# State sums of a selective-scan layer: accumulated TensorE transposes in place of fp32 identity matmuls, for seven of eight chunks

**Profile.** One profiled execution on the slowest core, in us unless ns is written; L12 is line 12 of the kernel. 1 busy time (PEld: TensorE's weight loads), 2 busy tenths in 40 slices (PEclk: granted clock), 3 DMA queues, 4 the chain that ended last, 5 costly groups with the idle time before them and its releaser, 6 DMA issues.

```text
span 187.0 us, 3198 instructions; the slowest of 8 cores (181.1 to 187.0 us)
## 1 busy us (share of the span) xinstructions
PE 163.2 (87%) x1131; PEld 145.7 (78%) x1131; DVE 114.2 (61%) x240; ACT 111.8 (60%) x312; POOL 117.4 (63%) x89
## 2 busy tenths in 40 slices
PE   5399999356998877787789999999999999999994
PEld 5299899356987656566566998989999898978893
DVE  2328555799999999999947044343324324174563
ACT  2336698246676776668851574968477484954230
POOL 5001335594977767667299458598979969649120
PEclk9999999955899999999999999999999999999999
DMA  4899955999999999600001001978593960000001
GB/s 68 235 338 322 360 127 142 329 202 299 314 351 317 361 330 368 289 2 5 0 0 63 4 0 42 307 328 298 174 363 128 384 228 5 0 0 0 0 5 56
DMA packets 7054, 33.38 MB, mean 179 GB/s; under 512 B 925, under 2 KB 1597, under 8 KB 4350
## 3 DMA queue, kind: packets, MB, share of 16 engines
q1 hardware_dynamic: 7038, 33.18, 53.8%
HBM read 32.89 MB, written 0.28 MB: 177 GB/s over the span
## 4 chain that ended last, share of the span: by engine, by line
PE 51%; issue 20%; DVE 12%; DMA 9%; POOL 3%; ACT 1%; SPq 1%; DVEq 0%; POOLq 0%
PE bank L1013 19%; PE bank L1005 5%; PE bank L1007 5%; PE bank L1006 5%; DVE ch L799 4%; DMA bbc<-bc_rows 4%; PE bank L1171 4%; DMA w_big<-in_w_x_in 4%; DVE bank L788 3%; PE bank L1180 2%; PE bank L1129 2%; POOL dbu L361 1%; PE bank L1041 1%; POOL dbu L375 1%; DMA bc_rows<-ssm 1%
## 5 line engine op out<-in xcount | busy, mean ns | idle before, releaser
L524 ACT ACTIVATE bank<-bank,na 128x127 f32<-128x127 f32 x124 | 34.4, 342 | 19.2 <-DVE bank L771 19.1
L1129 PEld LDWEIGHTS bank<-ch,ident 128*128 128x128 f32 x256 | 30.6, 191 | 15.3 <-DVE ch L799 14.8
L1129 PE MATMUL bank<-ch,ident 128*128 128x128 f32 x256 | 34.3, 281 | 9.0 <-DVE ch L799 9.0
L389 POOL TENSOR_TENSOR w_big_lo<-w_big,wd_hi 128x2048 fp32r<-128x2048 f32 (+1 forms) x9 | 36.9, 4097 | 8.4 <-ACT wd_hi L590 8.4
L375 POOL TENSOR_TENSOR dbu<-dtu,bbc 128x1024 f32<-128x1024 f32 x14 | 33.1, 2372 | 9.6 <-DVE bank L788 7.1
L788 DVE TENSOR_TENSOR_SCAN bank<-bank,dbu 128x512 f32<-128x512 f32 x32 | 38.9, 1216 | 0.0
L1013 PEld LDWEIGHTS bank<-xt,wq_sb 128*128 128x128 f32 x256 | 29.8, 192 | 0.6
L1013 PE MATMUL bank<-xt,wq_sb 128*128 128x128 f32 x256 | 30.0, 275 | 0.0
L582 ACT ACTIVATE pr<-sm,nmx 128x128 f32<-128x128 f32 x32 | 12.5, 390 | 16.0 <-DVE nmx L868 16.0
L799 DVE TENSOR_TENSOR ch<-bank,cbc 128x512 f32<-128x512 f32 x32 | 21.7, 680 | 0.0
L1013 PE MATMUL bank<-ctx_sb,w_kv 128*128 128x128 f32 x64 | 11.2, 351 | 6.2 <-DVE conv L734 4.7
(11 more groups left out here) (158 smaller groups left out, 303.2 us busy)
## 6 DMA issues: line engine op xcount, KB each, us to landing
w_big<-in_w_d SPq DMA_DIRECT2D x8, 1024.0 KB, 13.5
wq_sb<-in_w_q SPq DMA_DIRECT2D x8, 1024.0 KB, 17.0
w_big<-in_w_x_in SPq DMA_DIRECT2D x4, 512.0 KB, 8.2
w_big<-in_w_gate SPq DMA_DIRECT2D x4, 512.0 KB, 12.7
wo_sb<-in_w_out SPq DMA_DIRECT2D x1, 2048.0 KB, 18.5
w_kv<-in_w_v SPq DMA_DIRECT2D x1, 2048.0 KB, 28.2
w_kv<-in_w_k SPq DMA_DIRECT2D x1, 1024.0 KB, 16.7
w_kv<-in_w_k SPq DMA_DIRECT2D x2, 512.0 KB, 9.1
```

The lines of the kernel that those rows point to most:

```text
L389: nc.gpsimd.tensor_tensor(wd_lo[:, s, heads], wd_sb[:, s, heads], wd_hi[:, g % WD_HI_SLOTS, heads].bitcast(F32), ALU.subtract).then_inc(wd ...
L524: last = act(bank[q % 4][:, SEQ * n + 1:SEQ * (n + 1)], source, ACT.Exp, scale=na[:, c, PART * j + n:PART * j + n + 1])
L1129: ins = mm(to, ident[:, :], ch[:, q % CH_SLOTS, SEQ * n:SEQ * (n + 1)], start=False, stop=q % PARTS == PARTS - 1 and n == PART - 1)
```

**Starting point.**

| | us |
|---|---|
| time, median of 3 runs (lowest to highest) | 190.83 (190.63 to 190.83) |
| span of the profiled execution, slowest of 8 cores | 187.0 |
| spans of the eight cores | 181.1 to 187.0 |
| PE / PEld busy | 163.2 / 145.7 |
| DVE busy | 114.2 |
| ACT busy | 111.8 |
| POOL busy | 117.4 |
| mean granted clock, slowest core | 0.973 |

**Task.**

```python
# x: (8, 128, 512). The first layer, per batch row: L = 128 tokens, D_IN = 1024 channels, N = 16 states
def step(state, inp):
    dt_t, B_t, C_t, u_t = inp
    dA = jnp.exp(dt_t[..., None] * A)
    state = state * dA + (dt_t * u_t)[..., None] * B_t[:, None, :]
    y = jnp.einsum('bdn,bn->bd', state, C_t)          # sum over the 16 states
    return (state, y)
_, ys = jax.lax.scan(step, init, xs)
y = ys.transpose(1, 0, 2) + x * D
y = y * jax.nn.silu(gate)
return y @ W_out.T
...
x = x + _L0_attn_ref(_layernorm(x), ...)              # the layer above
x = x + _L0_xattn_ref(_layernorm(x), ctx, ctx, ...)   # 32 query heads, 8 key/value heads
x = x + _L0_ffn_ref(_layernorm(x), ...)               # 64 low-rank experts, top 16
```

**Patch.** The sums of chunks 0 to 6 are no longer matmuls with the identity as weights, but transposes: each 128x128 piece of ud and ch is loaded as the weights, the identity streams through, and the transposed pieces accumulate in PSUM (is_transpose). The sum is then tokens x channels. ScalarE copies it to SBUF (turned_copy), and TensorE transposes it back into columns 128 to 255 of the same bank (turn_back, behind the sums of the second step of the next chunk). The gate reads it there; it now stands in VectorE's program in the fourth step of the next chunk, for every chunk but the last. The projection of a chunk stands behind the sums of the third step of the next chunk; that now holds for chunk 6 too, whose projection stood behind all sums of chunk 7. Chunk 7 keeps its fp32 matmuls.

```diff
@@ -140,6 +140,7 @@
                       for k in range(2))
             u1_less = sb("u1_less", [P, UNIT * SEQ], sc)
             y = sb("y", [P, 2, SEQ], sc)
+            y_turned = sb("y_turned", [P, 2, P], sc)
 
         with ExitStack() as sc:
             q_sb = sb("q_sb", [P, 2, HPG, SEQ], sc)
@@ -535,6 +537,11 @@
                 eng.wait_ge(v_full, k + 1)
                 act(v_hi[:, G // 2 * k:G // 2 * (k + 1), :].rearrange("p g t -> p (g t)"), v_bank[k],
                     ACT.Copy).then_inc(v_hi_ok, 1)
+
+            def turned_copy(c):
+
+                eng.wait_ge(ch_free, PARTS * (c + 1))
+                act(y_turned[:, c % 2, :], y_bank[c % 2][:, 0:P], ACT.Copy).then_inc(yt_ok, 1)
 
             for stage in range(3):
                 sigmoid(0, stage)
@@ -563,6 +570,8 @@
                     keys_copy(0)
                 if q == 6:
                     keys_copy(1)
+                if q >= 2 * PARTS - 1 and q % PARTS == PARTS - 1:
+                    turned_copy(q // PARTS - 1)
                 if q == STEPS - PARTS:
 
                     act(ctx_hi[:, :, :], ctx_sb[:, :, :], ACT.Copy).then_inc(ctx_hi_ok, 1)
@@ -803,11 +812,15 @@
             def gated(c):
 
 
-                eng.wait_ge(ch_free, PARTS * (c + 1))
+                if c < NC - 1:
+                    eng.wait_ge(y_full, c + 1)
+                else:
+                    eng.wait_ge(ch_free, STEPS)
                 eng.wait_ge(sg_ok, c // UNIT + 1)
                 if c >= 2:
                     eng.wait_ge(y_free, c - 1)
-                nc.vector.tensor_tensor(y[:, c % 2, :], y_bank[c % 2][:, 0:SEQ], sg[:, c, :], ALU.mult).then_inc(y_ok, 1)
+                at = slice(P, P + SEQ) if c < NC - 1 else slice(0, SEQ)
+                nc.vector.tensor_tensor(y[:, c % 2, :], y_bank[c % 2][:, at], sg[:, c, :], ALU.mult).then_inc(y_ok, 1)
 
             softplus_one(0)
             softplus_err(0)
@@ -841,9 +854,7 @@
                 if 2 <= q < STEPS - 2:
                     zero_first(q + 2)
 
-                if q == 2 * PARTS:
-                    gated(0)
-                if 2 * PARTS < q < 4 * PARTS and q % PARTS == 3 or q > 4 * PARTS and q % PARTS == 2:
+                if 2 * PARTS - 1 <= q and q % PARTS == PARTS - 1:
                     gated(q // PARTS - 1)
                 if q:
                     times_c(q - 1)
@@ -1122,15 +1133,29 @@
                 else:
                     eng.wait_ge(y_ok, c - 1)
                 to = y_bank[c % 2][:, 0:SEQ]
-                mm(to, ident[:, :], ud[:, c, :], start=True, stop=False)
+                turned = c < NC - 1
+
+                def add(part, first, last):
+                    if turned:
+
+                        return mm(to, part, ident[:, :], start=first, stop=last, is_transpose=True)
+                    return mm(to, ident[:, :], part, start=first, stop=last)
+
+                add(ud[:, c, :], True, False)
                 for q in range(PARTS * c, PARTS * (c + 1)):
                     eng.wait_ge(ch_full, q + 1)
+                    last = q % PARTS == PARTS - 1
                     for n in range(PART):
-                        ins = mm(to, ident[:, :], ch[:, q % CH_SLOTS, SEQ * n:SEQ * (n + 1)], start=False,
-                                 stop=q % PARTS == PARTS - 1 and n == PART - 1)
+                        ins = add(ch[:, q % CH_SLOTS, SEQ * n:SEQ * (n + 1)], False, last and n == PART - 1)
                     ins.then_inc(ch_free, 1)
-                    if 0 < c < NC - 1 and q % PARTS == PARTS - 2:
+                    if c and q % PARTS == 1:
+                        turn_back(c - 1)
+                    if c and q % PARTS == 2:
                         out_part(c - 1)
+
+            def turn_back(c):
+                eng.wait_ge(yt_ok, c + 1)
+                nc.tensor.transpose(y_bank[c % 2][:, P:P + SEQ], y_turned[:, c % 2, :], ident[:, :]).then_inc(y_full, 1)
 
             def out_part(c):
                 if c == 0:
@@ -1145,7 +1170,6 @@
                 project_keys(k)
             for c in range(NC):
                 state_sums(c)
-            out_part(NC - 2)
             out_part(NC - 1)
 
             project_values(0, range(KT))
```

More of the change, by code:

```diff
@@ L200, in bass_decoder @@
                              "ch_free", "y_ok", "o_full", "y_free"))
+        yt_ok, y_full = sem("yt_ok"), sem("y_full")
         k_full, k_ok, v_full, v_hi_ok, v_ok, ctx_hi_ok, ctx_ok, wv_hi_ok, wv_ok = (sem(n) for n in (
```

**Outcome.** Run time went up by 1.0%.

| | before | after |
|---|---|---|
| time, median (lowest to highest), us | 190.46 (188.74 to 191.61) | 191.93 (191.02 to 193.8) |
| ratio to before, 95% interval | | 1.0100 (1.0073 to 1.0127) |
| span of the slowest core, us | 187.0 | 190.2 |
| mean granted clock of that core | 0.973 | 0.910 |

In this comparison the changed kernel is about 1 per cent slower; a second one, told under the experiments, gave 1.0021 (0.9971 to 1.0071). The ratios in this document leave disturbed runs out, so a ratio can differ from that of two medians.

What follows compares the result with a forecast made beforehand. VectorE was taken to set the pace, so lighter TensorE work saves nothing. Losses of 1.2 us at full clock, plus about 1 us at the gate and 0 to 3 us in the tail if the clock falls: likeliest 193.0 us, range 191.2 to 195.6.

Steps and rivals of the forecast that it cites:

- the likeliest case of 193.0: Whole kernel: 193.0 us forecast as likeliest, range 191.2 to 195.6; chance of slower 0.78, same 0.10, faster 0.12.
- 1.2 us at full clock: Chunk 0, chunk 6's gate and its projection: about 0.3, 0.3 and 0.6 us lost together if the clock holds.
- VectorE sets the pace, and halving TensorE's work saves nothing.: Scan stage, about 49 to 95 us: TensorE's 9.0 us idle before sums ends with VectorE's products; lighter sums save nothing.
- TensorE may lose its clock: Emptier TensorE, chance 0.65: chunk 7's fp32 records then start at 1.2 GHz, at twice the price.
- The body keeps its pace apart from 0.3 us at chunk 0.: Chunks 0 to 6: copies and turns fit idle time; only chunk 0's late turned sum costs perhaps 0.3 us.
- Chunk 6's projection ahead of step 31's sums costs 0.6 us.: End of scan stage: projection between sums of steps 30 and 31 adds 0.94 us, less about 0.3: +0.6 us.
- The gate of chunk 6 is delayed by about 0.3 us.: Its gate follows the turn, behind step 29's eight records, and delays step 30's products by about 0.3 us.
- At half clock the gate loses 1 us more and the tail up to 3.: If the clock falls: steps 28 and 29 delay the gate about 1 us more; rest of tail adds 0 to 3.

**Why the prediction came out as it did.**

The time, 191.93 us against 190.46 before, lies in the range of 191.2 to 195.6 and on the slower side, as forecast; the likeliest case of 193.0 was 1.1 us too high. Several of the steps to it were wrong, and the main cost arose where the prediction had put almost none, so that the range held is partly luck. Of its 1.2 us at full clock, 0.9 stood at the end of the scan stage; from the 29th of the 32 scans to the end the kernel lost only 0.24 us (99.55 against 99.31), and the larger part came from the gates ahead of it, of which the prediction had put those of chunks 1 to 5 at nothing.

The main cause is VectorE waiting at the gate for a sum that TensorE turns too late. In the kernel before, the stretch from the eighth scan to the end takes 137.01 to 137.16 us on all cores; in the changed kernel 137.60 to 138.45, 0.8 to 1.0 us more in the mean. Of that, 0.6 us arises between the eighth scan and the 29th, at the gates of chunks 0 to 5 (38.33 and 38.41 us in two profiles, 37.76 before); with a full step put between turn and gate nothing was lost there (37.57, with one gate of 0.2 us fewer in the stretch). With that step, transposes in six chunks alone and the end of the stage as before, the kernel took 1.0002 of the time before (0.9975 to 1.003), at a mean clock of 0.917 to 0.945, and on the five cores that waited for no turned sum the stretch took 137.05 to 137.12 us. So neither the transposes nor the lower clock showed a price of its own. The clock is not the only reason for a late sum: with the new places of gates and projection alone and fp32 sums, chunk 0's gate, now one step earlier, lost 1.0 to 1.5 us on four of eight cores, and the kernel took 1.005 of the time before (1.0013 to 1.0087).

- "VectorE sets the pace, and halving TensorE's work saves nothing." Right. The 112 pieces became 112 records instead of 224, and TensorE's idle time before them, ended by VectorE's products, grew to 14.1 us. No stretch ahead of the residual became shorter.

- "TensorE may lose its clock" (chance 0.65). Right: the mean clock of the slowest core fell from 0.973 to 0.910, in swings between 1.00 and 0.50 inside the scan stage. With three fp32 matmuls added in each step of chunks 1 to 6 it stayed at 1.00 from 48 us on, on core 5. The Trainium skill, "TensorE: Matmul & The Clock Gate", Part 4, says that a transpose does not count as busy in the same way as a matmul. The traces agree, at 0.50 with transposes and 1.00 with the matmuls added, but they do not single it out, for TensorE also has fewer records to run.

- "The body keeps its pace apart from 0.3 us at chunk 0." This step failed. Chunk 0 lost 0.2 to 0.3 us in the mean, as said, but the gates of chunks 1 to 5 lost another 0.3 to 0.4. The prediction put the price of the low clock in the last chunk alone, and took it that copies and turns cost nothing because they fit into idle time; it did not ask when the gate needs them. At full clock the turn ends 0.24 us ahead of the gate; at half clock the four pieces and the turn take 0.60 us longer, and the gate is held by 0.37. Four profiles with these places of turn and gate hold 160 gates of chunks 1 to 5: where the turn's record took 0.37 to 0.42 us (half clock), 31 of 33 steps were held, 2.23 us in the mean (1.94 is a gate's step without a wait); where it took 0.34 or less, 9 of 127, 1.95 us in the mean. With the added matmuls none of the 32 gates of chunks 2 to 5 was held.

- "Chunk 6's projection ahead of step 31's sums costs 0.6 us." The size was right, the path wrong. (A projection takes 1.02 us at full clock; the 0.94 was half of a row in which the second one waits for its gate.) The residual comes 3.91 us after VectorE's last product instead of 3.27, yet the stretch behind it shrinks from 88.25 to 87.51. The layer norm's output xn, which VectorE writes, did not end before GpSimd had split the value weights (w_kv_r, a rounded and a remaining part): it ended 0.46 to 0.48 us after the split on all sixteen cores of the first profiles of the two kernels. So there was slack ahead of it, which the prediction overlooked: in the profile xn stands as VectorE's own work and not as a wait (1.86 us for two halves that take 0.74 where the split is done). With chunk 6's projection put back behind all sums the residual came 0.65 us sooner and the stretch from the eighth scan to the end stayed the same (137.84 against 137.90 us). With GpSimd's split started earlier as well, xn took 0.74 us and the stretch fell to 137.15. The Trainium skill, "SBUF — State Buffer", Who interferes with whom, says that VectorE and GpSimd share a pair of SBUF ports, and that a VectorE instruction in a two-port mode, which tensor_scalar can enter, and a GpSimd one block each other for a whole instruction. That xn, a tensor_scalar, ends just behind GpSimd's last instruction fits; that the ports are the reason was not tested.

- "The gate of chunk 6 is delayed by about 0.3 us." Right in size (from the 29th scan to VectorE's last product 8.13 us instead of 7.79), but most of it vanishes in the same slack. What reached xn from the last steps is mainly ScalarE's copy of chunk 6: it stands ahead of ScalarE's first rounding of the value weights, with which the split begins, and that rounding began 0.16 us later (4.19 us after the 29th scan instead of 4.03).

- "At half clock the gate loses 1 us more and the tail up to 3." Hardly in this kernel: on its slowest core the clock was back at 1.00 by the last two steps, and the gate of chunk 6 waited 0.22 to 0.23 us on 15 of 16 cores of two profiles, 0.62 on one. It did happen with the full step put between turn and gate of chunks 0 to 5 and chunk 6 still turned: there the gate of chunk 6 came about 1 us late on three of eight cores, and the kernel took 1.0058 of the time before (1.0023 to 1.0092).

What stays open: the stretch from the eighth scan to the end grew by 0.8 to 1.0 us in the mean of the cores, and the measured difference is 1.4 to 2.4 us by the first comparison and -0.6 to 1.4 by the second (interval of the ratio times the time before). The time is that of the slowest of eight cores, and waits that fall differently on each core can raise it by more than their mean. The spans of the cores show some of that, in the mean of the runs: with that projection put back the mean core was 1.02 us longer than before and the slowest 1.55, with the new places alone 0.80 and 1.34, with the full step 0.62 and 1.10; with the added matmuls both were 0.93 longer, and with six chunks turned 0.28 and 0.0, though there the stretch was still 0.4 us longer in the mean of eight cores (137.51). So stretch and time agree only to about half a microsecond. How far the stretch ahead of the eighth scan contributes was not settled either: it was 15.26 and 15.73 us in two profiles of the kernel before, and 15.96 and 16.05 in two of the changed one.

**What to carry to other kernels.**

Before lightening an engine that has slack, ask who reads its results, and how soon: work that is cheaper but has one more hand-over (copy, turn) needs room between its end and its reader, counted at the engine's lower clock. A full step between turn and gate removed every such wait where the turn stood behind transposes; behind fp32 sums at the low clock it was too little on three of eight cores (0.8 to 1.3 us). And before pricing a delay near the end of a stage, look at how long the next instructions take, not only at what released them: an instruction that runs 1.86 us where it can take 0.74 may be waiting for someone, and then delays ahead of it may be free.

**What the runs showed of the hardware that was not expected.**

- VectorE's tensor_scalar (SBUF to SBUF, fp32) ended 0.46 to 0.48 us after the last of a row of GpSimd's tensor_tensor, on all sixteen cores of the first profiles of the two kernels; on the slowest cores its two halves took 1.86 us (before) and 1.05 (after) instead of the 0.74 that they took where the row had ended before them. The trace shows it as busy time, not as a wait.
- A 128x128 fp32 transpose is one record: four of them take 0.66 us at full clock and 1.11 at half, on the slowest core of the changed kernel. An identity matmul of the same piece is two records.
- In a stage mostly of transposes the granted clock swings between its two levels, 1.00 and 0.50, every few microseconds (on the slowest core 0.59 from 60 to 64 us, 1.00 from 68 to 72, 0.50 from 76 to 80) and differently on each core: chunk 0 was turned at half clock (0.42 us) on two cores of the changed kernel's first profile and at full clock (0.27 us) on six.
